# Attention and experts of a layer in one block, first weights loaded during the attention, and a reordered first attention

### What is the reference?

```python
x = x + _L0_xattn_ref(_layernorm(x), ctx_1024, mask, ...)      # 4 heads, rotary, masked
x = x + _L0_ffn_ref(_layernorm(x), Wg, W1, b1, W2, b2)         # 8 experts, top 2
x = x + _L1_xattn_ref(_layernorm(x), ctx_1024, ctx_1024, ...)  # 16 heads
x = x + _L1_ffn_ref(_layernorm(x), gate_W, ...)                # 8 experts, two passes, layer norm
x = x + _L2_xattn_ref(_layernorm(x), ctx_1024, ctx_1024, ...)  # mLSTM
x = x + _L2_ffn_ref(_layernorm(x), W_r, W_k, W_v, mu_r, mu_k)
x = x + _L3_xattn_ref(_layernorm(x), ctx_1024, ctx_1024, ...)  # 16 heads
x = x + _L3_ffn_ref(_layernorm(x), router_w, router_b, W, V, W_out)  # 8 experts, top 2, gated
```

### What does the change do?

- The attention and the experts of layers 0, 1 and 3 become one block each: every engine runs the attention's program and goes straight on with the experts'. The barrier between them is gone; VectorE waits for the last addition to x.
- The weights of the first two experts are issued by SyncE, behind the attention's own loads, not by ScalarE at the start of the experts. For this the large tiles of the attention lie in `took`, which the experts use at their end.
- In the first attention ScalarE copies the next batch's transposes before the first exponent, does the exponents without a copy between them, and normalizes the context earlier. VectorE scales the last head before it adds the batch before. Moments, root and normalization of the router come one step earlier, behind the attention's own work of the step.
- At its start the fill for the mask is made before the first rotation, the tables load includes `pads`, and the weights are loaded in another order.
- The context no longer stays in SBUF after the first layer: layer 2 loads it again, and GpSimd waits for it.

Lines that only move to another indentation are left out.

```diff
+def in_one_block(nc, PS, rt, attend, experts):
+    def of_attention():
+        rt.in_banks([PS[0]], [PS[1]], PS[1])
+    def of_experts():
+        rt.in_banks([PS[0], PS[1]], [PS[2], PS[3]], PS[4])
+    with nc.Block() as block:
+        @block.sync
+        def _(sync):
+            attend.sync(sync)
+            experts.sync(sync)
+        @block.gpsimd
+        def _(pool):
+            attend.gpsimd(pool)
+            experts.gpsimd(pool)
+        @block.scalar
+        def _(act):
+            of_attention()
+            attend.scalar(act)
+            of_experts()
+            experts.scalar(act)
...
 def mha_block ...
-        q, k = sb("q", [P, 2, 2, DC, S]), sb("k", [P, 2, 2, DC, S])
-        q_top = sb("q_top", [P, 2, 2, DC, S])
+    q = sb("q", [P, 2, 2, DC, S])
+    q_top, k = (took[:, at:at + 4, :, :].rearrange("p (r i) c s -> p r i c s", i=2) for at in (8, 12))
-        probT = sb("probT", [P, SLOTS, TPB, S])
+    probT = took[:, 0:SLOTS, :, :]
...
         if s == 7 and b:
             add(b - 1)
+        vector.wait_ge(added, B)
...
 def moe_block ... sync_program
+        for n in range(WB - 1):
+            load(sync, n)
...
 def moe_block ... scalar_program
-            for n in range(WB - 1):
-                load(n)
-            for b in range(routed, B):
-                rt.turned(act, b)
+        rt.turned(act, B - 1)
...
-                        load(n + WB - 1)
+                    load(act, n + WB - 1)
...
 def l0_attention ... gpsimd_program
         for w_ in range(B + 1):
-                if w_ >= 2:
-                    rt.root(pool, w_ - 2)
-                    rt.normalize(pool, w_ - 2)
             if w_ + 2 < B:
                 roots(w_ + 2)
+            if 0 < w_ < B:
+                rt.root(pool, w_ - 1)
+                rt.normalize(pool, w_ - 1)
...
 def l0_attention ... scalar_program
-                if now:
-                    exponent(w_, 0)
             if more:
                 turned(w_ + 1)
             if now:
+                exponent(w_, 0)
                 exponent(w_, 1)
             if w_:
                 encoded(w_ - 1)
             if now:
                 exponent(w_, 2)
+                exponent(w_, 3)
                 copy(w_, 0)
             if more:
                 keys(w_ + 1)
-                if now:
-                    exponent(w_, 3)
-                if more:
                 values(w_ + 1)
             if now:
                 copy(w_, 1)
+            if w_ + 2 < B:
+                normalize(w_ + 2)
+            if now:
                 copy(w_, 2)
             if w_ >= 2:
                 rt.turned(act, w_ - 2)
             if now:
                 copy(w_, 3)
-                if w_ + 2 < B:
-                    normalize(w_ + 2)
...
 def l0_attention ... vector_program
         moments_in(1)
+        vector.wait_ge(kept_ready, 1)
+        vector.tensor_scalar(fill[:, :, :], kept[:, :, :], -MASK_FILL, MASK_FILL, ALU.mult, ALU.add).then_inc(fill_ready, 1)
         vector.wait_ge(tables_in, 16)
         turn_k(0)
         turn_q(0)
         normalize(1)
-            vector.wait_ge(kept_ready, 1)
-            vector.tensor_scalar(fill[:, :, :], kept[:, :, :], -MASK_FILL, MASK_FILL, ALU.mult, ALU.add).then_inc(fill_ready, 1)
         rt.begin(vector)
         for w_ in range(B + 1):
             now, more = w_ < B, w_ + 1 < B
-                if w_ >= 2:
-                    vector.wait_ge(added, w_ - 1)
-                    rt.moments_of(vector, w_ - 2)
...
             if more:
                 turn_q(w_ + 1)
-                if w_:
-                    add(w_ - 1)
             if now:
                 reciprocal(w_, 3)
-                if w_ >= 3:
-                    rt.place(vector, w_ - 3)
             if w_ + 2 < B:
                 moments_in(w_ + 2)
+            if w_:
+                add(w_ - 1)
+            if 0 < w_ < B:
+                vector.wait_ge(added, w_)
+                rt.moments_of(vector, w_ - 1)
+            if w_ + 2 < B:
                 normalize(w_ + 2)
+            if w_ >= 3:
+                rt.place(vector, w_ - 3)
             if w_ >= 2:
                 rt.choose(vector, w_ - 2)
+        vector.wait_ge(added, B)
...
 layer 2, attention
+            sync.dma_start(context[:, :, :], G.ctx_rows).then_inc(context_landed, 16)
...
+            pool.wait_ge(context_landed, 16)
             for t in range(0, NT, 4):
                 ins = pool.tensor_copy(vaug[:, t:t + 4, 0:HEADS * VW].rearrange("p t (h v) -> p t h v", v=VW)[:, :, :, 0:DH],
-                                       G.context[:, t:t + 4, :].rearrange("p t (h v) -> p t h v", v=DH))
+                                       context[:, t:t + 4, :].rearrange("p t (h v) -> p t h v", v=DH))
```

More of the change, by code:

```diff
@@ new lines, in sync_program, with gpsimd_program @@
+    def sync_program(sync):
+        for b in range(B):
+            after(sync, v_done, b - 1)
+            sync.dma_start(ctxT[:, b % 2, :, :], ctx_t[b].rearrange("(c p) n -> p c n", p=P)).then_inc(ctx_landed[b % 2], 16)
+    def gpsimd_program(pool):
+        layer_norm_root(pool, G, rstd, var_eps, var_ready, rstd_ready)
+        pool.wait_ge(rstd_ready, 1)
+        pool.wait_ge(w_landed, 16 * 2)
+        for b in range(B + 3):
+            if b < B:
+                after(pool, xT_done, b)
+                for i in range(TPB):
+                    t = TPB * b + i
+                    ins = pool.tensor_scalar(xn[:, i, :], X[:, t, :], moments[:, t, 0:1], rstd[:, t:t + 1],
+                                             ALU.subtract, ALU.mult)
+                ins.then_inc(xn_ready, 1)
+                pool.wait_ge(xn_ready, b + 1)
+                x = X[:, TPB * b:TPB * (b + 1), :]
+                pool.tensor_tensor(x, x, bo.unsqueeze(1).to_broadcast([P, TPB, D]), ALU.add).then_inc(bo_added, 1)
+            if b >= 4:
+                rt.root(pool, b - 4)
+                rt.normalize(pool, b - 4)
+            if b >= 5:
+                rt.scatter(pool, b - 5)
@@ new lines, in scalar_program, with keys, x_turned, queries @@
+    def scalar_program(act):
+        act.wait_ge(w_landed, 16 * 2)
+        act.mul(nbq[:, :], bq, -0.25)
+        act.mul(q_scale[:, 0:1], G.const("even16"), -0.25)
+        act.mul(q_scale[:, 1:2], G.const("odd16"), -0.25).then_inc(nbq_ready, 1)
+        act.wait_ge(nbq_ready, 1)
+        def keys(b):
+            act.wait_ge(k_done, b + 1)
+            after(act, t_done, HEADS * (b - 1))
+            for p, rows in enumerate(("even16", "odd16")):
+                for c in range(DC):
+                    ins = act.activation(k[:, b % 2, p, c, :], ps_q[:, c * S:(c + 1) * S], ACT.Identity,
+                                         bias=bk[:, DC * p + c:DC * p + c + 1], scale=G.const(rows))
+            ins.then_inc(k_ready, 1)
+        def x_turned(b):
+            act.wait_ge(xT_done, b + 1)
+            after(act, q_done, b)
+            act.copy(xnT[:, :, :].rearrange("p c s -> p (c s)"), ps_x[:, :]).then_inc(xnT_ready, 1)
+        def queries(b):
+            act.wait_ge(q_done, b + 1)
+            after(act, s_done, HEADS * (b - 1))
+            after(act, top_ready, 4 * (b - 1))
+            for p in range(2):
+                for c in range(DC):
+                    ins = act.activation(q[:, b % 2, p, c, :], ps_q[:, c * S:(c + 1) * S], ACT.Identity,
+                                         bias=nbq[:, DC * p + c:DC * p + c + 1], scale=q_scale[:, p:p + 1])
+            ins.then_inc(q_ready, 1)
+        def exponent(n):
+            act.wait_ge(t_done, n + 1)
+            after(act, pv_done, (n - SLOTS) // 4 + 1)
+            act.activation(probT[:, n % SLOTS, :, :].rearrange("p c s -> p (c s)"), ps_t[n % 2][:, :], ACT.Exp,
+                           scale=-1.0).then_inc(prob_ready, 1)
+        def outputs(g):
+            act.wait_ge(pv_done, g + 1)
+            after(act, oT_done, 2 * (g // 4))
+            act.copy(oT[:, g % 4, :], ps_o[:, 0:S]).then_inc(oT_ready, 1)
+        def enc_turned(b):
+            act.wait_ge(encT_done, b + 1)
+            after(act, out_done, b)
+            act.copy(encT[:, :, :].rearrange("p c s -> p (c s)"), ps_x[:, :]).then_inc(encT_ready, 1)
+        keys(0)
+        x_turned(0)
+        queries(0)
+        for u in range(LAST + PAIRS):
+            b, s = divmod(u, PAIRS)
+            if 0 <= u - BEHIND < LAST:
+                exponent(2 * (u - BEHIND))
+                exponent(2 * (u - BEHIND) + 1)
+            if u % 2 and 0 <= (u - 5) // 2 < 4 * B:
+                outputs((u - 5) // 2)
+            if s == 0 and b + 1 < B:
+                x_turned(b + 1)
+            if s == 1 and b + 1 < B:
+                queries(b + 1)
+            if s == 2 and b + 1 < B:
+                keys(b + 1)
+            if s == 4 and b >= 2:
+                rt.turned(act, b - 2)
+            if s == 6 and b:
+                enc_turned(b - 1)
+            if s == 7 and b >= 2 and not rt.joint:
+                rt.weigh(act, b - 2)
@@ new lines, in moe_block @@
```

(304 more changed lines are left out.)

1882 lines of the change are left out of this document (735 added, 1147 removed).

### What did one profiled run look like?

How to read it: one execution, slowest core, us unless ns; L and a number is a source line. 1 busy time by engine, 2 the same in 40 slices (tenths; PEclk the granted TensorE clock), 3 DMA queues, 4 the chain that set the end, 5 groups by cost and what they waited for, 6 DMA issues and landing times. The chain is left out here.

```text
span 1698.9 us, 29823 instructions
## 1 busy us (share of the span) xinstructions
PE 1222.7 (72%) x9320; PEld 973.9 (57%) x9320; DVE 872.2 (51%) x2624; ACT 443.9 (26%) x1000; POOL 478.6 (28%) x495
## 2 busy tenths in 40 slices
PE   5877299927898974986950466638789887489991
PEld 4665289925565643876840255536456564378881
DVE  5765334463465653333555667656356565333334
ACT  3544011103544530110100111113355553110000
POOL 0243522213224225222235046610322422311110
PEclk9999699968999985997985877869799999699996
DMA  7000533230000006534431000000000000524216
GB/s 218 1 27 26 173 125 118 95 125 24 8 26 20 27 14 236 179 128 134 158 98 49 0 1 0 0 19 13 14 8 26 20 27 17 194 76 151 85 45 207
DMA packets 87017, 123.72 MB, mean 73 GB/s; under 512 B 11552, under 2 KB 61344, under 8 KB 86656
## 3 DMA queue, kind: packets, MB, share of 16 engines
q1 hardware_dynamic: 45360, 49.84, 9.5%
q10 hardware_dynamic: 30208, 40.65, 7.2%
q0 software_dynamic: 11344, 31.92, 5.0%
HBM read 84.24 MB, written 38.13 MB: 72 GB/s over the span
## 5 line engine op out<-in xcount | busy, mean ns | idle before, releaser
L1308 PEld LDWEIGHTS bank<-f_xT,f_up 128*128 128x128 f32 x2144 | 262.4, 196 | 8.7 <-DVE f_xT L1185 3.6
L1308 PE MATMUL bank<-f_xT,f_up 128*128 128x128 f32 x2144 | 263.8, 280 | 2.1 <-DVE f_xT L1185 2.1
L333 DVE TENSOR_REDUCE mha_nmax<-bank 128x2 f32<-128x512 f32 x256 | 170.3, 687 | 179.6 <-PE bank L452 176.5
L1317 PE MATMUL bank<-f_down,f_hT 128*128 128x256 f32 x832 | 200.4, 384 | 16.7 <-DVE f_hT L1219 16.7
L452 PE MATMUL bank<-mha_k,mha_q 32*128 32x256 f32 x1024 | 150.1, 411 | 56.5 <-DVE mha_nmax L333 37.1
L269 ACT ACTIVATE mha_probT<-bank 128x512 f32<-128x512 f32 x256 | 139.3, 598 | 163.7 <-PE bank L460 150.9
L1317 PEld LDWEIGHTS bank<-f_down,f_hT 128*128 128x128 f32 x832 | 150.6, 191 | 39.9 <-issue 22.9
L460 PE MATMUL bank<-mha_q_top,mha_k 32*128 32x256 f32 x1024 | 150.3, 409 | 2.2 <-DVE mha_q_top L342 2.0
L452 PEld LDWEIGHTS bank<-mha_k,mha_q 32*128 32x128 f32 x1024 | 91.0, 188 | 98.1 <-DVE mha_nmax L333 55.2
L1048 POOL DMA_INDIRECT yout<-f_y,f_to x66 | 63.4, 961 | 286.1 <-DVE f_y L1243 166.4
L781 POOL DMA_INDIRECT rows<-r_src,r_slots x96 | 95.7, 997 | 146.6 <-DVE r_slots L774 115.1
(11 more groups left out here) (287 smaller groups left out, 2273.6 us busy)
## 6 DMA issues: line engine op xcount, KB each, us to landing
f_up<-in_W ACTq DMA_DIRECT2D x32, 512.0 KB, 4.2
f_down<-in_W ACTq DMA_DIRECT2D x24, 512.0 KB, 4.8
f_xt<-rows SPq DMA_DIRECT2D x88, 132.0 KB
f_took<-yout SPq DMA_DIRECT2D x32, 256.0 KB, 5.9
f_xt<-rows SPq DMA_DIRECT2D x20, 264.0 KB, 2.7
mha_ctxT<-in_ctxT SPq DMA_DIRECT2D x16, 256.0 KB
f_up<-in_V ACTq DMA_DIRECT2D x8, 512.0 KB, 3.7
f_down<-in_Wout ACTq DMA_DIRECT2D x8, 512.0 KB, 6.4
```

Of the source, the lines that this page charges most:

```text
L333: vector.tensor_reduce(nmax[:, p, :, at], ps_s[n % 2][:, :].rearrange("p (k s) -> p k s", s=S), AX.X, ALU.min).then_inc(max_ready, 1)
L1308: ins = pe.matmul(into, up[q][i][:, c, m * P:(m + 1) * P], xT[:, c, :], start=c == 0, stop=c == DC - 1)
L1317: ins = pe.matmul(ps_y[:, 0:D], hT[:, m, :], down[q][:, m, :], start=m == 0, stop=m == HC - 1)
```

### How long did it take before?

| | |
|---|---|
| time, median of 3 | 1709.55 us (1703.37 to 1709.66) |
| profiled execution, its own time | 1700.54 us |
| its span | 1698.9 us |
| granted TensorE clock, mean | 0.878 |
| busy: TensorE matmul, VectorE | 1222.7 us (72%), 872.2 us (51%) |
| busy: GpSimd, ScalarE | 478.6 us (28%), 443.9 us (26%) |
| DMA | 123.72 MB, mean 73 GB/s |

### Did it help?

Run time went up by 1.2%.

| | before | after |
|---|---|---|
| time, median of 10 | 1702.64 us (1700.75 to 1710.02) | 1725.49 us (1720.57 to 1731.38) |
| ratio | | 1.0123, 95% interval 1.0099 to 1.0147: slower, by 1.2% |
| profiled execution, its own time | 1700.54 us | 1718.75 us |
| its span | 1698.9 us | 1717.1 us |

The account below looks back on a forecast made before the run. Bound by engines taking turns in the attentions and one dependent chain from last add to first expert matmul, with TensorE mostly idle. Gains 6 + 3.5 + 3.5 + 7.5 + 4 - 1 = 23.5 us gave 1686 us, range 1674 to 1699.

Parts of the forecast that it names:

- the reorder inside the first attention: First attention's loop: routing moves behind the next step's VectorE work; 0.5 us gained in each of 8 steps, 4 us.
- The way to a slower time that was named: First attention: exponents before first copy, VectorE's tail may delay next maximum; 4.5 us a step, 36 lost, 1726 us; slower 0.04.
- The borders between attention and experts: Last add to root, layers one, two, four: earlier routing or issues, no barrier; gains 6, 3.5, 3.5 us.
- The early weights: Scatter and gather before the experts: weights leave this time, where DMA is at 1.01; 2.5 us for each of three layers, 7.5.
- The second read of the context in layer 2: Third layer: reading 2 MB again takes 5.7 us at 371 GB/s, GpSimd waits mostly off the path; cost 1 us.

### Why was the prediction wrong?

**The cause of the slower time.** The new order inside the first attention's loop: with the loops in their old order, and everything else of the change kept, the kernel took 1692.5 us. Two moved statements are the loss. VectorE's add of the batch before came to stand behind the last head's scaling and the next batch's moments; it reads the PSUM bank that the next value projection overwrites, so TensorE waited 4.3 us for it in each of five steps and 2.2 in a sixth, where it had waited 0.45 or less. ScalarE's normalization of the context came to stand ahead of a copy that TensorE needs, and waited there for GpSimd's roots: 3.3 us in step 0, and, once the add is back in its place, 1.9 to 2.0 us in each of five further steps. The attention's last add moved from 176.7 to 212.5 us. With the add alone put back the kernel took 1704.0 us, with the normalization alone 1722.2, with both 1688.4, against 1725.5 for the change and about 1703 to 1705 before.

**The step that failed: the reorder inside the first attention, taken as 0.5 us gained in each of 8 steps, 4 us.** The attention became 35.8 us longer. The prediction argued from one wait of ScalarE for a maximum, 5.98 us, and from the router's work moving behind the step's own work. That wait stands in the last step, where the reorder left it: 5.40 us after the change, 5.78 with both statements put back. And it did not ask which engine waits for what VectorE now does later. The dependency stood in the text of the kernel: the value projection of a step waits for the add of the batch before. The row of the trace before to look for was the projection's, with 0.44 us of wait for the add. A wait that shows at all says that the add came last there already, so any delay of it goes straight to TensorE: between the rotation and the add there is now a scaling of 0.69 us and the moments, from 56.26 us until the add's start at 58.45. With the add alone put back 1.31 us of the 4.30 stay, so about 3.0 us are what the add's place cost there.

**The clock multiplied it.** About two thirds of the 35.8 us are not waiting. TensorE was busy 144.0 us in the attention's loop with about as many matmuls as took 120.1 us before, at a mean granted clock of 0.80 in place of 0.96. In step 1 TensorE stood idle for 4.30 us, up to 59.2 us; the granted clock was 0.50, which is 1.2 GHz, from 58 to 71 us, and 1.00 again from 72 to 79. The eight matmuls behind that wait took 1.97 us, those behind 0.44 us before the change 1.10. With both statements put back the loop's clock was 0.97 and TensorE busy for 120.0 us. This agrees with the Trainium skill, "TensorE: Matmul & The Clock Gate", section "HAM oscillation — how this bites in real kernels", by which a wait that returned in each turn of one kernel's loop made TensorE begin each turn at the lower of its clocks, 1.2 GHz; there the wait is for a DMA, here it was for VectorE. It went the same way behind four of the five waits of 4.3 us (1.97 us for the eight matmuls), in part behind the fifth (1.42), and not behind the wait of 2.18 us (1.10).

**The way to a slower time that was named: right in size by luck, wrong in cause.** The prediction saw one way to lose: all exponents now stand ahead of the first copy, and VectorE's tail may hold up the next maximum, at 4.5 us a step 36 us and 1726 us. The time was that. But with the exponents left ahead of the copies, and with only the add and the normalization put back, nothing of the loss remained (1688.4 us). VectorE's tail did hold something up, but TensorE's projection and not a maximum. The chance of 0.04 for a slower kernel was too low: a reorder of two engines' programs in a loop of eight steps was priced as a small gain, with no reading of who waits for whom.

**The borders between attention and experts: the dropped barrier and GpSimd's issues, right in size.** 13 us were forecast for the way from the last add to the root that GpSimd takes for the router's last batch, in three layers (6, 3.5, 3.5); 11.3 came (6.2, 1.9, 3.2). In layer 0 5.0 of the 6.2 us came also with the routing left in its old place in the loop. Layer 1 got less, since GpSimd reached its six issues, 3.28 us together, hardly earlier: the scatter of an earlier batch ended only at 669.98 us, 0.6 us ahead of the end of the last add. With both statements put back layer 1 got 3.3.

**The early weights, mis-sized: 7.5 us forecast, nothing clear of the scatter measured.** The weights of the first two experts were to leave the time of scatter and gather, and they did: the DMA share in the gap fell from 1.01 to 0.39. But from the root to the first gathered tile the three layers took 60.8 us together (61.4 before), and 61.5 to 62.9 in four other kernels with the early weights. Full DMA queues beside an idle TensorE were taken for the reason of the idling. By the order of the trace, what lay on the path was the chain of root, routing, scatters and gather; no run undid the early weights alone.

**The second read of the context in layer 2, forecast as a loss of 1 us: no cost shown.** GpSimd waited 3.9 us for it, but from the start of layer 2 to layer 3's first add five kernels with the second read took 345.0 to 347.2 us, the kernel before 345.7.

With the two statements in place again the change is worth what the borders give, and some of the rest of the order: 16.9 us (1688.4 against 1705.2 us), where 23.5 had been forecast. That 1688.4 lies near the 1686 of the forecast is chance in part, for the forecast was counted down from 1709.55 us, the median of three; ten executions gave 1702.64.

### What carries over to other kernels?

Before a statement is moved in an engine's program, look up who waits for what it releases, a PSUM bank above all, and whether that engine waited for it before: a wait that shows, however short (0.44 us here), says that there is no slack. In a loop, two engines that each hold up a third in the same step can in part hide each other (24.1 and 5.9 us undone singly, 39.7 together); undo both before judging either. And a transfer that fills a gap is its cause only if the gap's end waits for it.

### What did the runs show of the hardware?

- Waits of some 4 us that came back in five of the eight steps, with one of 3.1 us in step 0, cost more in the clock than in themselves: 23.9 us of the 35.8 us were longer matmuls. In the kernel with only the add put back, waits of 1.31 and 1.73 us in step 1 left the matmuls behind them at full speed in that step (1.10 us for eight, 0.63 for four); the mean clock of its loop was 0.90, with 0.52 behind the wait of 3.11 us in step 0 (from 41.3 to 48 us).
- Taking 0.6 of the DMA share out of a stretch of layer 1 (1.01 to 0.39) did not shorten the chain of dependent scatters and gathers that ran through it (21.1 us before, 21.4 after).
